# The expert features of the stream normalised on GpSimd in place of VectorE

### Which function is being tuned?

```python
    x = L0_attn_x
    ...
    x = x + 0.5 * _L1_ffn_ref(_layernorm(x, axis=-1), L1_ffn_classifier_weight, ...)
    x = x + _L1_attn_ref(_layernorm(x, axis=-1), L1_attn_Wq, L1_attn_bq, ...)
    x = x + 0.5 * _L1_ffn_ref(_layernorm(x, axis=-1), L1_ffn_classifier_weight, ...)
    ...
        logits = x @ classifier_weight.T
        scores = jax.nn.softmax(logits, axis=-1)
        _, topk_idx = jax.lax.top_k(scores + e_score_correction_bias[None, :], K)
        ...
            gate, up = jnp.split(x @ Wgu.T, 2, axis=-1)
            y = jax.nn.silu(gate) * up @ Wd.T
            return (out + we[:, None] * y, None)
```

### What was edited?

`norm` moves from VectorE's program to GpSimd's. In the stream it stands in unit 14 behind the product `weigh` of that unit. The normalisations of blocks 0 and 1 stand at the head of GpSimd's stream, the second behind a wait for the turn of the first, as all later ones wait for the turn before (`xn` has one buffer for them).

```diff
@@ tail_pool
+            def norm(m):
+                if m < CHUNKS:
+                    ln_ready(g, s, part_of(m * CHUNK_T))
+                else:
+                    g.wait_ge(S("tail_rstd"), NEXT_LN["ff1", m - CHUNKS])
+                if m:
+                    g.wait_ge(S("f1_xT"), m)
+                normalise(g, xn[:, 0], m % CHUNKS * CHUNK_T, CHUNK_T).then_inc(S("f1_xn"), 1)
+
...
+                if k == NORM_AT and m + 2 < BLOCKS:
+                    norm(m + 2)
                 if m == 0 and k in (13, 15):
                     ln_pool(g, s, 3 + (k > 13))
 
             loaded(g, "bo1")
+            norm(0)
+            norm(1)
             units(g, step)
@@ tail_dve
-            def norm(m):
-                if m < CHUNKS:
-                    ln_ready(v, s, part_of(m * CHUNK_T))
-                else:
-                    v.wait_ge(S("tail_rstd"), NEXT_LN["ff1", m - CHUNKS])
-                normalise(v, xn[:, 0], m % CHUNKS * CHUNK_T, CHUNK_T).then_inc(S("f1_xn"), 1)
...
-                if k == NORM_AT and m + 2 < BLOCKS:
-                    norm(m + 2)
...
-            norm(0)
             low_features(0)
             v.wait_ge(S("la_Dm"), 1)
             shifted(0)
             scores(0)
             choose(0)
             shares(0)
-            norm(1)
             units(v, step)
```

### Where does the old version spend its time?

The page is one execution under the profiler, slowest core; times in us unless marked ns, Lnnn a source line. Parts: engine busy times, 40 slices in busy tenths (PEclk is TensorE's granted clock), DMA queues, the critical chain, the costliest instruction groups (busy, mean ns, idle before and its releaser), DMA issues.

```text
span 1367.5 us, 27348 instructions
## 1 busy us (share of the span) xinstructions
PE 1145.5 (84%) x9416; PEld 693.7 (51%) x9416; DVE 1018.8 (75%) x2523; ACT 689.7 (50%) x1191; POOL 723.7 (53%) x809
## 2 busy tenths in 40 slices
PE   1059497789998888889597799999999999999998
PEld 1047375355665555467474344555544555444443
DVE  6647166678888788656256888888898887888875
ACT  3234144255555545443243566655666556666665
POOL 4436546033333436536446666565666565666665
PEclk9999697699999999879799999999999999999999
DMA  9261413400000000201303544444325444455553
GB/s 244 59 142 41 140 58 83 64 2 2 2 2 2 2 1 23 58 7 39 113 29 84 118 103 123 118 109 104 101 74 123 110 99 115 118 136 135 136 136 83
DMA packets 89712, 110.60 MB, mean 81 GB/s; under 512 B 10206, under 2 KB 52960, under 8 KB 88940
## 3 DMA queue, kind: packets, MB, share of 16 engines
q1 hardware_dynamic: 84460, 98.32, 29.5%
q0 software_dynamic: 5120, 10.53, 2.4%
HBM read 88.81 MB, written 20.00 MB: 80 GB/s over the span
## 4 chain that ended last, share of the span: by engine, by line
PE 51%; DVE 27%; POOL 7%; ACT 7%; issue 6%; DMA 2%; SPq 0%; POOLq 0%; DVEq 0%; ACTq 0%
POOL R L1213 3%; DVE PS L1305 3%; PE PS L728 3%; DVE R L1298 3%; PE PS L713 2%; DVE R L1778 2%; DVE xn L397 2%; PE PS L709 2%; PE PS L976 2%; DVE R L1786 2%; PE PS L978 2%; PE PS L977 2%; PE PS L968 2%; PE PS L967 2%; PE PS L966 2%
## 5 line engine op out<-in xcount | busy, mean ns | idle before, releaser
L1132 ACT ACTIVATE R<-PS 128x512 f16<-128x512 f32 x256 | 152.4, 595 | 181.3 <-DVE PS L1305 177.8
L1213 POOL TENSOR_TENSOR R<-R,stage_b 128x512 f32<-128x512 f32 x128 | 162.4, 1276 | 115.9 <-ACT R L1125 72.9
L1213 POOL TENSOR_TENSOR R<-R,V 128x512 f32<-128x512 f32 x128 | 163.6, 1281 | 109.2 <-ACT R L1125 99.4
L1305 DVE SCALAR_TENSOR_TENSOR PS<-PS,R 128x512 f32<-128x512 f32 x256 | 177.7, 694 | 56.8 <-POOL R L1213 53.0
L1125 ACT ACTIVATE R<-PS 128x512 f32<-128x512 f32 x256 | 152.4, 596 | 52.2 <-PE PS L958 44.1
L1298 DVE TENSOR_TENSOR R<-PS,R 128x512 f16<-128x512 f32 x256 | 173.9, 679 | 0.1
L606 POOL DMA_INDIRECT tokens_y<-R,target x96 | 98.7, 1028 | 99.1 <-ACT R L810 86.9
L1910 POOL TENSOR_TENSOR carrier<-minus_half 128x1 f32<-128x1 f32 x128 | 25.3, 197 | 212.6 <-ACT R L1702 212.2
L1702 ACT ACTIVATE R<-PS 128x768 f32<-128x768 f32 x128 | 103.6, 809 | 55.7 <-PE PS L1566 54.1
L976 PE MATMUL PS<-R,wd_hi 128*128 128x512 f16 x256 | 97.4, 380 | 25.6 <-ACT R L1136 13.2
L956 PE MATMUL PS<-XH,wg_hi 128*128 128x512 f16 x256 | 97.6, 381 | 10.1 <-ACT R L1125 10.0
(11 more groups left out here) (286 smaller groups left out, 3183.0 us busy)
## 6 DMA issues: line engine op xcount, KB each, us to landing
stage_b<-route_w SPq DMA_DIRECT2D x128, 256.0 KB, 4.2
V<-route_w SPq DMA_DIRECT2D x128, 256.0 KB, 4.9
sorted_x<-zeros SPq DMA_DIRECT2D x24, 258.0 KB, 10.1
R<-sorted_x SPq DMA_DIRECT2D x12, 516.0 KB, 5.3
R<-in_w SPq DMA_DIRECT2D x2, 2048.0 KB, 9.1
R<-tokens_y SPq DMA_DIRECT2D x6, 512.0 KB, 4.9
out<-X SPq DMA_DIRECT2D x8, 256.0 KB, 2.3
X<-in_x SPq DMA_DIRECT2D x3, 512.0 KB, 10.6
```

The lines of the kernel that those rows point to most:

```text
L1132: act.activation(h_hi[:, k % H_BUF, :], PS[:, 2 + k % 4, :], ACT.Copy).then_inc(S("f1_hi"), 1)
L1213: g.tensor_tensor(t1[:, k % 2, :], gate[:, k % 2, :], wb[slot // 2][:, slot % 2, k % 2, :], ALU.mult)\
L1305: v.scalar_tensor_tensor(PS[:, 2 + k % 4, :], PS[:, 2 + k % 4, :], INV_A, t1[:, k % 2, :], ALU.mult, ALU.mult)\
```

### How long did it take before?

| | |
|---|---|
| median of 3 runs | 1366.36 us (1365.79 to 1367.23) |
| profiled execution, its time | 1369.24 us |
| profiled execution, its span | 1367.5 us |
| busy: TensorE / VectorE / ScalarE / GpSimd | 84% / 75% / 50% / 53% of the span |
| chain that ended last | TensorE 51%, VectorE 27%, GpSimd 7%, ScalarE 7% |
| normalisation into `xn` and `xa` on VectorE, 192 instructions in all | median 338 to 341 ns each |

### What did the forecast say?

The prediction took the very first normalisation, late in GpSimd's order and followed by a chain without overlap, to decide the time: 1366.4 + 15.4 (later start) - 1.5 (blocks without attention) = 1380.3 us, range 1375 to 1387 us.

### Did it help?

The edit cost 1.8% of the run time.

| | before | after |
|---|---|---|
| median | 1366.33 us (1365.79 to 1367.23, 4 runs) | 1390.85 us (1390.48 to 1391.91, 4 runs) |
| profiled execution: time, span | 1369.24 us, 1367.5 us | 1391.03 us, 1389.3 us |
| busy VectorE / GpSimd | 1018.8 / 723.7 us | 991.7 / 772.8 us |

The changed kernel is slower: ratio 1.018, 95% interval 1.0162 to 1.0198, or 24.5 us between the medians. The profiled execution of before lay 2.9 us above its median, that of after 0.2 us, so the two spans differ by only 21.8 us.

The account below looks back on a forecast made before the run.

Parts of the forecast that it names:

- the first normalisation's place in GpSimd's order: At the stream's start: behind the previous stage's last two additions, TensorE's turn and so the stream start about 15.4 us later.
- the chain from turn to first product: At the stream's start: features through spread loads form one chain of 16.0 us, with nothing left to overlap with.
- the cost of one normalising instruction on GpSimd: In GpSimd's normalisation: estimated 0.3 to 0.5 us for each of four instructions, 1.2 to 1.9 us together.
- GpSimd's extra pass would be absorbed: In unit 14 of the stream: GpSimd waits before most products, so a pass of under 2 us should be absorbed.
- the six blocks without attention would give 1.5 us back: In the stream's six blocks without attention: relieving VectorE was allowed a gain of 1.5 us in all.
- VectorE's pass of 1.82 us: Inside the stream: VectorE loses this pass per block; if VectorE paced all fourteen, 25.5 us return, ending near 1356 us.
- In the blocks with attention nothing came back: In stream blocks with attention: VectorE already idled 2.17 us waiting for TensorE's output matmuls, so losing its pass returns nothing.

### Why was the prediction wrong?

The prediction had the direction and the main cause right and the size too small: 1380.3 us with a range of 1375 to 1387 us, against 1390.85 us.

**The main cause of the measured time is the first normalisation's place in GpSimd's order.** Every engine works its program in order, and on GpSimd the first normalisation stands behind the last sends of the stage before and two additions that wait for loads. Counted from the end of GpSimd's last send, the first product of the stream came 29.43 us later in the changed kernel and 12.60 us later in the kernel before: 16.8 us more. TensorE's turn, which transposes the normalised features, stood 3.42 us ahead of that send's end before and 13.50 us behind it after. Of these 16.9 us, 10.2 us are the additions and their loads, 3.4 us the sends, and 3.3 us the pass itself. With only the start back on VectorE the kernel took 1374.83 us, with only the start on GpSimd 1383.29 us (before: 1367.17 us beside both). That the additions' share is one of place is shown by moving the instruction ahead of them, on the same engine and with a pass as long (3.14 us): 8.9 us of the changed kernel's time came back. The sends' share and the pass's own length, 6.7 us together, were not parted by a run.

The prediction named this step, and the chain from turn to first product that has nothing to overlap with: it forecast 16.0 us for that chain, and it took 15.93 us (766.68 less 750.75). That it came so close is partly luck. The granted clock over the chain was 0.65 after the change and 0.89 before, and the turn alone took 1.09 us in place of 0.63 us; the store of the routing weights took 1.60 us in place of 2.09 us and made up for it.

**The term that was mis-sized: the cost of one normalising instruction on GpSimd.** The prediction estimated 0.3 to 0.5 us each, 1.2 to 1.9 us for four, from another operation's pass with one input over 128x128 (290 ns) and from a product over 128x512 with two inputs (1276 ns). It took 794 ns in the mean, and 3.13 us for four. Neither of the two rows was this operation: a subtraction and a multiplication with two values per partition. At the start the mistake was worth about 1.5 us: 16.8 us measured, 15.4 us forecast.

**The step that failed: that GpSimd's extra pass would be absorbed, and that the six blocks without attention would give 1.5 us back.** The stream works each block in 16 units, and the pass stands behind GpSimd's product of unit 14. The prediction took it as absorbed because GpSimd waits before most products; but at the place, in block 11 of the kernel before, GpSimd had waited only 0.62 us ahead of unit 15's product and 1.94 us ahead of the next. In such blocks TensorE is the limit (busy for 98.6 of 101.5 us in three of them) and runs a little ahead. The pass of 3.12 us put unit 15's product off until VectorE's product had waited 3.04 us, and the chain then ran over GpSimd, VectorE and ScalarE instead of staying on TensorE. Three such blocks, 11 to 13, together took 103.80 us and not 101.52 us, and blocks 0 to 2 lost 4.10 us. The stream in sum took 6.5 us more in the trace, where the prediction had 1.5 us less, so this is most of the miss: 8.0 us of it, and the start's 1.5 us the next. (Start and stream make 23.3 us in the traces; the 1.2 us up to the medians' 24.5 us are less than single runs of one kernel differ by: 1364.97 to 1369.45 us for before.)

When the pass was cut into halves of 1.57 us in two units, with the start on VectorE, the same work on GpSimd cost nothing: 1367.61 us against 1367.17 us. So the pass might have been absorbed at the length that the prediction gave it. The 1.5 us would still not have come: with the halves absorbed and VectorE relieved, blocks 11 to 13 took 101.52 us, the same as before.

Two figures of the prediction's working are off without bearing on the outcome. Four times 0.3 to 0.5 us is 1.2 to 2.0 us. VectorE's pass of 1.82 us, taken for all fourteen blocks, holds where attention runs; in the other six it took 2.10 to 2.64 us.

**What held.** In the blocks with attention nothing came back, and in seven of the eight nothing was lost: those took 293.38 us after and 293.49 us before. The eighth, the first of them, lost 1.10 us behind the late products of the block ahead. VectorE had 27.1 us less work and waited 40.0 us longer for GpSimd (93.0 us before its product, 53.0 us before the change). VectorE was busy for most of the stream, but where the pass stood it had slack; the forecast that relieving it there gives nothing was right.

**VectorE or GpSimd for this operation.** The operation has one tensor input and took 794 ns on GpSimd against a median of 341 ns on VectorE, 2.3 times as long. In the stream the gap was smaller: VectorE's pass of four took 1.82 to 2.64 us there, GpSimd's 3.12 us. The Trainium skill, "GPSIMD Engine Reference", section 4.1 (Engine selection), advises VectorE for elementwise work and calls GpSimd about two times slower with two inputs, and roughly at line rate with one. The trace agrees with the advice and not with the last part, and the measurement decides. No run here shows how much of it is a fixed cost of the instruction.

### What carries over to other kernels?

Before work moves to an engine with spare time, read what stands ahead of it in that engine's program, at the first use above all: a steady state with slack says nothing of the hand-over between two stages, where one late pass here cost 16.8 us and fourteen in the stream 6.5 us. Read the slack at the place, too, and not from the engine's waits in sum. Price the moved operation by a row of the same operation on the new engine, and if there is none, give the estimate a range of a factor of two or more. A pass that is too long for the slack at one place may cost nothing in two halves: 3.12 us in one unit cost 0.76 us a block in blocks 11 to 13, twice 1.57 us in two units nothing.

### What did the runs show of the hardware?

A normalising instruction over 128x128 took 782 to 802 ns on GpSimd in the changed kernel, and up to 862 ns in the kernel with the first normalisation moved ahead of the additions. On VectorE the same instruction took 327 ns at the least and up to 1390 ns: four took 1.11 us where GpSimd sat idle nearly throughout (at 743.33 us in the kernel before), and 1.82 to 3.35 us in the stream, beside GpSimd's products and passes.

VectorE's instructions with two inputs in SBUF also lengthen when GpSimd adds: the product over 128x160 took 1.42 us during the additions and 0.32 us without them, and a subtraction over 128x160 took 0.77 us and 0.32 us. Both ended just under 0.2 us after the addition beside them had ended (744.45 us behind 744.26 us, 746.84 us behind 746.66 us), as if held until then. The Trainium skill, "SBUF — State Buffer", section "Who interferes with whom", says that a VectorE instruction with two inputs in SBUF contends with a GpSimd instruction that reads SBUF. The Trainium skill, "SBUF — State Buffer", section "Summary: rules for kernel authors", says that the second of the two to issue then fully blocks until the first finishes. The trace agrees with both, with 1.1 us for this one product.
